# Two bias additions folded into TensorE accumulation, and GpSimd's spectral products given to VectorE

**Trace summary.** One profiled execution on the slowest core, in us unless ns is written; L12 is line 12 of the kernel. 1 busy time (PEld: TensorE's weight loads), 2 busy tenths in 40 slices (PEclk: granted clock), 3 DMA queues, 4 the chain that ended last, 5 costly groups with the idle time before them and its releaser, 6 DMA issues.

```text
span 890.2 us, 12344 instructions
## 1 busy us (share of the span) xinstructions
PE 747.5 (84%) x4400; PEld 691.5 (78%) x4400; DVE 666.1 (75%) x1007; ACT 305.6 (34%) x584; POOL 402.8 (45%) x225
## 2 busy tenths in 40 slices
PE   7787637897799959897789869897789779897788
PEld 5766536896689958896689859896689769896688
DVE  7979696669777796779687795779677886779620
ACT  1225101653036400743046400743046401732053
POOL 0201353349423781359334761369234861469043
PEclk9879768899899988998899988998899989998889
DMA  9400021001000000001000000001000100000001
GB/s 242 138 2 1 1 80 54 1 1 39 11 19 1 21 19 22 6 0 38 11 17 0 30 8 27 1 0 38 11 17 0 36 5 19 0 11 0 11 12 33
DMA packets 10049, 21.80 MB, mean 24 GB/s; under 512 B 855, under 2 KB 6851, under 8 KB 9386
## 3 DMA queue, kind: packets, MB, share of 16 engines
q1 hardware_dynamic: 9660, 20.22, 7.4%
q10 hardware_dynamic: 366, 1.27, 0.5%
HBM read 15.66 MB, written 5.80 MB: 24 GB/s over the span
## 4 chain that ended last, share of the span: by engine, by line
issue 36%; POOL 21%; DVE 17%; PE 15%; ACT 1%; POOLq 0%; DVEq 0%; ACTq 0%
POOL at L1232 7%; POOL uc L1226 4%; PE banks L522 4%; PE banks L455 3%; POOL h L1274 3%; PE banks L540 3%; DVE ln L1020 3%; DVE ln L1088 2%; POOL rs L1240 2%; DVE uc L1056 2%; POOL res L1259 2%; DVE xf L1099 2%; DVE xf L1103 2%; PE banks L483 2%; POOL rs L1244 1%
## 5 line engine op out<-in xcount | busy, mean ns | idle before, releaser
L483 PE MATMUL banks<-idft,xf 118*128 118x236 f32 x384 | 119.5, 489 | 95.0 <-DVE xf L1103 95.0
L1232 POOL TENSOR_TENSOR at<-full,at 128x354 fp32r<-128x354 f32 x112 | 156.6, 1416 | 88.1 <-ACT at L798 87.4
L483 PEld LDWEIGHTS banks<-idft,xf 118*128 118x128 f32 x384 | 101.4, 269 | 111.1 <-DVE xf L1103 83.8
L540 PE MATMUL banks<-fc,at 128*118 128x256 f32 x1152 | 147.4, 284 | 2.7 <-POOL at L1232 2.7
L540 PEld LDWEIGHTS banks<-fc,at 128*118 128x118 f32 x1152 | 140.0, 180 | 5.3 <-POOL at L1232 4.7
L522 PE MATMUL banks<-zt,fc 128*128 128x354 f32 x768 | 143.1, 345 | 0.6 <-DVE zt L1041 0.6
L522 PEld LDWEIGHTS banks<-zt,fc 128*128 128x128 f32 x768 | 135.1, 204 | 0.9 <-DVE zt L1041 0.9
L797 ACT ACTIVATE full<-banks,small 128x354 f32<-128x354 f32 x128 | 71.5, 558 | 154.9 <-POOL at L1232 103.9
L455 PE MATMUL banks<-xt,win 128*128 128x356 f32 x576 | 98.9, 329 | 0.8 <-issue 0.7
L455 PEld LDWEIGHTS banks<-xt,win 128*128 128x128 f32 x576 | 96.4, 192 | 2.2 <-issue 2.1
L1226 POOL TENSOR_TENSOR uc<-vf,kf 118x512 f32<-118x512 f32 x32 | 72.3, 2282 | 52.2 <-ACT vf L681 52.1
(11 more groups left out here) (126 smaller groups left out, 1089.2 us busy)
## 6 DMA issues: line engine op xcount, KB each, us to landing
out<-res SPq DMA_DIRECT2D x21, 236.0 KB
xp<-in_x SPq DMA_DIRECT2D x8, 588.0 KB, 4.2
setup<-in_fc_q SPq DMA_DIRECT2D x2, 1024.0 KB, 6.2
setup<-in_fc_scales SPq DMA_DIRECT2D x2, 1024.0 KB, 8.9
proj<-in_proj SPq DMA_DIRECT2D x2, 635.2 KB, 14.9
ids<-in_ids SPq DMA_DIRECT2D x8, 128.0 KB, 6.9
w<-in_w SPq DMA_DIRECT2D x1, 768.0 KB, 11.1
vf<-in_win SPq DMA_DIRECT2D x1, 768.0 KB, 17.3
```

Source lines behind the costliest of these rows:

```text
L483: o = mm(bk[:, q, k * BL:(k + 1) * BL], xf[j][:, f % 2, q, k * 128:(k + 1) * 128], idft[:, f, :], start=(f == 0 and k == 0), stop=(f == 3) ...
L540: o = mm(bk[0:T, down_bank(t), (t % 2) * D:(t % 2 + 1) * D], at[:, ap, k, (t % 3) * T:(t % 3 + 1) * T], fc2[:, wq, k, :], start=(k == 0 an ...
L1232: g.tensor_tensor(at[:, 1, u % 8, :], full[:, u % 2, :], at[:, 0, u % 8, :].bitcast(F32), ALU.subtract).then_inc(s.at_lo, 1)
```

**Timings so far.**

| | value |
|---|---|
| median of the timed runs | 891.59 us |
| the profiled execution: no time of its own is listed beside the three above; its span | 890.2 us |
| PE (TensorE matmul) busy | 747.5 us, 84% of the span, 4400 instructions |
| DVE (VectorE) busy | 666.1 us, 75%, 1007 instructions |
| POOL (GpSimd) busy | 402.8 us, 45%, 225 instructions |
| ACT (ScalarE) busy | 305.6 us, 34%, 584 instructions |
| chain that ended last, by engine | issue 36%, POOL 21%, DVE 17%, PE 15%, ACT 1% |

**Task.**

```python
h = concatenate([silu(patches @ W1 + b1) @ W2 + b2, text_embedding], axis=1)   # (8, 708, 256)
# gated long convolution, on n = layernorm(h)
x0, x1, v = split(short_conv(n @ W_in + b_in), 3)
v = v * x1
v = irfft(rfft(v) * conj(rfft(k))) + filter_bias       # causal, over the 708 rows
h = h + (v * x0) @ W_out + b_out                       # b_out: first bias of the change
# feed-forward block, on the norm of h
r = layernorm(h)
z = silu((gamma * layernorm(r) + beta) @ w1 + fc1_bias) @ w2 + fc2_bias        # fc2_bias: the second
h = h + r + 0.5 * z
```

**Change tried.** Both biases become rows of a matmul. A `ones` tile (every element -1) is the stationary operand and `biasr`, zero but for two rows that hold the negated bias in two parts, is the moving one. One such matmul closes each of the six accumulation groups of `output` and each of the six of `down`. GpSimd's two additions over 118x1536 elements, and the two semaphores that announced them, go. GpSimd's `far` and `near` products go too; VectorE computes all products of `product(i, j, d)` itself, into `ta` and `tb`. VectorE's setup gains two memsets and two small instructions; the biases are loaded to 2 partitions in place of 118.

```diff
@@ -186,7 +183,8 @@
         wout = sb("wout", [128, 2, D])
-        biases = sb("biases", [T, 2, D])
+        ones = sb("ones", [128, T], F32R)
+        biasr = sb("biasr", [128, 2, D], F32R)
         fc1 = sb("fc1", [128, 2, 2, FF], F32R)
...
@@ -295,7 +289,7 @@
         mat_loads = [(idft[lo:hi], a["idft"][lo:hi]) for lo, hi in SPREAD] + [
-            (wout[:], a["wout"]), (biases[:].rearrange("p a c -> p (a c)"), a["biases"].partition_broadcast(T))]
+            (wout[:], a["wout"]), (bias_raw, a["biases"].partition_broadcast(2))]
         TEXT, FILTER, SPECTRUM = 16 * len(text_loads), 16 * len(filter_loads), 16 * len(spectrum_loads)
...
@@ -474,7 +468,7 @@
                     pe.wait_ge(s.vf_done, 6 * i + 5)
-                pe.wait_ge(s.pw_done, 23 * i + 12 * j + 12 - j)
+                pe.wait_ge(s.pw_done, 28 * i + 14 * j + 14)
                 for q in range(NQ):
...
@@ -490,10 +484,14 @@
                     pe.wait_ge(s.y_done, 6 * i + 2 * j + 2)
+                    if j == 0:
+                        pe.wait_ge(s.bias_rows, 2)
                     for t in (2 * j, 2 * j + 1):
                             o = mm(bk[0:T, (3 + j) % 4, (t % 2) * D:(t % 2 + 1) * D],
-                                   yt[:, k, t * T:(t + 1) * T], wout[:, k, :], start=(k == 0), stop=(k == 1))
+                                   yt[:, k, t * T:(t + 1) * T], wout[:, k, :], start=(k == 0), stop=False)
+                        o = mm(bk[0:T, (3 + j) % 4, (t % 2) * D:(t % 2 + 1) * D], ones[:], biasr[:, 0, :],
+                               start=False, stop=True)
                     o.then_inc(s.o_ready, 1)
...
@@ -539,7 +537,9 @@
                                    at[:, ap, k, (t % 3) * T:(t % 3 + 1) * T], fc2[:, wq, k, :],
-                                   start=(k == 0 and (ap, wq) == PARTS[0]), stop=(k == 7 and (ap, wq) == PARTS[-1]))
+                                   start=(k == 0 and (ap, wq) == PARTS[0]), stop=False)
+                    o = mm(bk[0:T, down_bank(t), (t % 2) * D:(t % 2 + 1) * D], ones[:], biasr[:, 1, :],
+                           start=False, stop=True)
                     if t % 2:
...
@@ -857,6 +857,8 @@
+            v.memset(biasr[:].bitcast(F32), 0.0)
+            v.memset(ones[:].bitcast(F32), -1.0)
             v.memset(uc_all[HID:HID + 1, 36 * 2 * KF:36 * 2 * KF + 2 * L], 1.0).then_inc(s.memsets, 1)
...
@@ -943,7 +945,11 @@
             dve.wait_ge(s.loads_mats, MATS)
-            v.tensor_scalar(fb2, fb2, 0.5, None, ALU.mult).then_inc(s.pwr_const, 1)
+            v.tensor_copy(biasr[0:2].rearrange("p a c -> p (a c)"), bias_raw).then_inc(s.bias_rows, 1)
+            dve.wait_ge(s.bias_rows, 1)
+            v.scalar_tensor_tensor(out=biasr[0:2].rearrange("p a c -> p (a c)"),
+                                   in0=biasr[0:2].rearrange("p a c -> p (a c)").bitcast(F32), scalar=iotap[0:2, 0:1],
+                                   in1=bias_raw, op0=ALU.mult, op1=ALU.subtract).then_inc(s.bias_rows, 1)
...
@@ -1067,38 +1073,26 @@
-                base = 23 * i + 12 * j + (0, 4, 9 - j)[d]
+                base = 28 * i + 14 * j + (0, 4, 9)[d]
                 if d == 0:
                     dve.wait_ge(s.y_ready, 3 * i)
-                    dve.wait_ge(s.res_done, i)
+                    dve.wait_ge(s.res_norm_done, 6 * i)
                     dve.wait_ge(s.xt_ready, 3 * i + 3)
                 x = xf[j][:, :, d:NQ, :]
-                if d < 2:
-                    t0 = x if d == 0 else ta[:, :, 0:nq, :] if j == 0 else near
-                    t1 = tb[:, :, 0:nq, :]
-                    for part, t in ((0, t0), (1, t1)):
-                        if (j, d, part) == (1, 1, 0):
-                            continue
-                        if d and part == 1:
-                            dve.wait_ge(s.pw_done, base)
-                        v.tensor_tensor(t, bc(vf[:, j, part, 0:nq, :], 1, 2), bc(kf[:, j, d, :, :], 2, nq), ALU.mult
-                                        ).then_inc(s.pw_done, 1)
-                    n = 2 - (j == 1 and d == 1)
-                    dve.wait_ge(s.pw_done, base + n)
-                    if (j, d) == (1, 1):
-                        dve.wait_ge(s.near_done, i + 1)
-                else:
-                    t0, t1 = far[:, j, 0], far[:, j, 1]
-                    n = 0
-                    dve.wait_ge(s.far_done, 4 * i + 2 * j + 2)
+                t0 = x if d == 0 else ta[:, :, 0:nq, :]
+                t1 = tb[:, :, 0:nq, :]
+                for part, t in ((0, t0), (1, t1)):
+                    v.tensor_tensor(t, bc(vf[:, j, part, 0:nq, :], 1, 2), bc(kf[:, j, d, :, :], 2, nq), ALU.mult
+                                    ).then_inc(s.pw_done, 1)
+                n = 2
                 if d:
+                    dve.wait_ge(s.pw_done, base + 1)
                     v.tensor_tensor(x, x, t0, ALU.add).then_inc(s.pw_done, 1)
-                    n += 1
-                    dve.wait_ge(s.pw_done, base + n)
+                    n = 3
+                dve.wait_ge(s.pw_done, base + n)
                 v.tensor_tensor(x[:, 0], x[:, 0], t1[:, 1], ALU.subtract).then_inc(s.pw_done, 1)
...
@@ -1215,16 +1208,7 @@
             g.tensor_tensor(win[:, 1], win_raw, win[:, 0].bitcast(F32), ALU.subtract).then_inc(s.win_split, 1)
-            pool.wait_ge(s.pwr_const, 2)
-            pool.wait_ge(s.loads_mats, MATS)
-            def far_product(i, j):
-                pool.wait_ge(s.vf_done, 6 * i + 3 + 3 * j)
-                pool.wait_ge(s.kf_steps, 12)
-                for part in range(2):
-                    g.tensor_tensor(far[:, j, part], bc(vf[:, j, part, 0:1, :], 1, 2), bc(kf[:, j, 2, :, :], 2, 1),
-                                    ALU.mult).then_inc(s.far_done, 1)
+            pool.wait_ge(s.pwr_const, 1)
...
@@ -1254,24 +1238,7 @@
                 if back:
-                    pool.wait_ge(s.res_norm_done, 6 * i)
-                    g.tensor_tensor(res[:], res[:], bc(fb2, 1, NT), ALU.add).then_inc(s.res_done, 1)
-                if front:
-                    far_product(i, 0)
-                if back:
-                    at_low(c, 8, 13)
-                if front:
-                    far_product(i, 1)
-                    pool.wait_ge(s.pw_done, 23 * i + 12)
-                    g.tensor_tensor(near, bc(vf[:, 1, 0, 0:2, :], 1, 2), bc(kf[:, 1, 1, :, :], 2, 2), ALU.mult
-                                    ).then_inc(s.near_done, 1)
-                if back:
-                    at_low(c, 13, 16)
-                if front:
-                    pool.wait_ge(s.ln1_done, 6 * i + 6)
-                    g.tensor_tensor(h, h, bc(bout, 1, NT), ALU.add).then_inc(s.h_bias_done, 1)
+                    at_low(c, 8, 16)
```

More of the change, by code:

```diff
@@ L108, in __init__ @@
         self.gbias_done = sem("gbias_done")
+        self.bias_rows = sem("bias_rows")
         self.pwr_const = sem("pwr_const")
@@ L115, in __init__ @@
         self.h_done = sem("h_done")
-        self.h_bias_done = sem("h_bias_done")
         self.st1_done = sem("st1_done")
@@ L138, in __init__ @@
         self.vf_done = sem("vf_done")
-        self.near_done = sem("near_done")
-        self.far_done = sem("far_done")
         self.pw_done = sem("pw_done")
@@ L154, in __init__ @@
         self.res_norm_done = sem("res_norm_done")
-        self.res_done = sem("res_done")
         self.zt_ready = sem("zt_ready")
@@ L244, in program @@
         iotap = view["iota_col"][0:V, :]
-        bout, fb2 = biases[:, 0, :], biases[:, 1, :]
         ids = ids_all[0:V, 0:NTXT].bitcast(I32)
@@ L256, in program @@
         xf = (xf0, xf1)
-        near = uc_all[0:T, 2 * L:2 * L + 4 * D].rearrange("p (b q c) -> p b q c", b=2, q=2)
-        far = uc_all[0:T, 2 * L:2 * L + 8 * D].rearrange("p (j a b q c) -> p j a b q c", j=2, a=2, b=2, q=1)
         frames_in = frame_consts[0:NF, 0:V + 2 * KF + 1]
@@ L274, in program @@
         idf = ids[:, 0:FR * B]
+        bias_raw = full[0:2, :, :].rearrange("p a c -> p (a c)")[:, 0:2 * D]
         sqv = uc_all[:, 0:36 * 2 * KF].rearrange("p (g k) -> p g k", g=36)
@@ L734, in spectrum_v @@
                 if j == 0:
-                    act.wait_ge(s.pw_done, 23 * i)
+                    act.wait_ge(s.pw_done, 28 * i)
                     act.wait_ge(s.o_ready, 3 * i)
@@ L985, in norm2 @@
             def norm2(c):
-                dve.wait_ge(s.res_done, c)
+                dve.wait_ge(s.res_norm_done, 6 * c)
                 moments(c, mv2, s.st2_done, s.mv2_done)
@@ L1109, in finish @@
                 if j == 0:
-                    dve.wait_ge(s.res_done, c + 1)
+                    dve.wait_ge(s.res_norm_done, 6 * c + 6)
                 rows = res[:, 2 * j:2 * j + 2, :].rearrange("p t c -> p (t c)")
@@ L1129, in residual @@
                     if j == 0:
-                        dve.wait_ge(s.h_bias_done, i + 1)
-                        dve.wait_ge(s.res_done, i)
+                        dve.wait_ge(s.res_norm_done, 6 * i)
```

**Forecast.** The prediction took VectorE and GpSimd together to bound the kernel where the change acts. A gain of 4.5 us on each of eight items, 36 us, plus 1 us in the last gave 891.6 - 37 = 855 us, between 840 and 874.

**Outcome.** Run time went down by 8.1%.

The kernel after took 817.60 us (median of 4 runs, 816.86 to 821.15), the one before 890.69 us (median of 4 runs): 73 us less, where 37 us were forecast. The ratio is 0.9189, with a 95% interval of 0.9162 to 0.9216, so 8.1% faster; it leaves out the run of 955.24 us, a slow one, and so goes by 889.79 us for the kernel before. The profile's span fell from 890.2 to 816.2 us, by 74.0 us.

A forecast was written before the change was run, and what follows sets the result against it.

The forecast's parts named there:

- Taking turns at SBUF: In the products: GpSimd's work adds its length to VectorE's; 10.5 us of GpSimd work leaves, 4.0 us of VectorE work comes.
- the net: At the products' end: up to 6.5 us sooner per item, counted as 5.5 because part of the h addition met no VectorE work.
- Gain of 4.5 us per item: On each of eight items: products 5.5 us sooner, less 1.0 us for bias matmuls on the path; 36 us in all.
- TensorE's cost of the biases: At the products: 12 more matmuls per item cost 1.5 us, 1.0 of it on the path, since TensorE has gaps only there.
- The `res` addition in the last item: Before `finish`: this 3.49 us addition no longer precedes it; after the setup's small additions, 1 us counts.
- The first item: Not treated separately: one of eight items, each forecast to gain 4.5 us.
- The way to the other side: TensorE takes 1.5 us, low halves leave 2 of 5.5 us: 0.5 us per item, 888 us; within 2% had 0.17.

**Why the prediction was right in direction and half the size.**

**The main cause.** The kernel became 73 us faster because GpSimd no longer stops VectorE during the spectral products and, through that, because TensorE no longer stops for 5 us ahead of the second inverse and runs that inverse at full clock. Of the 9.4 us that one pass of the loop lost on average, the products give 6.1 us (37.5 to 31.4 us). The second inverse gives 3.0 us: it fell from 8.1 to 5.05 us. About 1.3 us is TensorE's clock elsewhere in the loop. The bias matmuls take 1.0 us back.

**Taking turns at SBUF: right.** The prediction said that GpSimd's work adds its own length to VectorE's, and counted 10.5 us of GpSimd work out and 4.0 us of VectorE work in. It allowed 5.5 us for the net; 6.1 us were measured. Undisturbed, in half j=1 (the second half of the frequencies), the two `far` products cost VectorE 1.2 us and `near` 1.15 us; with two such pairs that is 3.6 us, a little less than forecast. One of its readings was wrong, without harm: it called the first 118x1536 product of half j=1 (1.76 us) nearly alone. GpSimd's `near` product started 0.05 us after it, and by its length it was the one that waited: it took 3.98 us, against 2.41 us in the first item, and the second product ended 1.6 us after it. The proof needs no dependence: in the kernel after, with 6.3 us of GpSimd work added whose result nobody reads (866.30 us in all), VectorE's instructions of 118x256 took 2.44 and 3.63 us in place of 0.42 us. So it is the sharing, not waiting for results. By the Trainium skill, page "SBUF — State Buffer", section "SBUF: two separate sides", a VectorE instruction with two SBUF inputs and a GpSimd one that reads SBUF exclude each other for the whole instruction. The trace agrees: with the products moved alone (838.07 us), one of these 118x256 instructions took 3.52 us and ended 0.3 us after a GpSimd addition of 3.86 us.

**Gain of 4.5 us per item: the step that failed.** The prediction listed what is removed and added, and let every matmul keep its duration. It quoted TensorE's stop of 5.26 us ahead of the first inverse, but took stops for lost time only. The stop ahead of the second inverse (4.99 us) is followed by 24 matmuls that take 8.08 us at a granted clock of 0.60. That loss was put at nothing. The change shortens the products until TensorE arrives with next to no stop, and the same matmuls take 4.97 us at 1.00. With the kernel before unchanged but for 36 useless matmuls in that stop, the time fell to 870.65 us, 20.7 us less, seven items at about 3 us. The missed term is thus measured by itself. The span fell by 74 us, 37 more than forecast. Of these, the second inverse is 21; some 9 are clock elsewhere in the loop, 4 the products' 0.6 us a pass, and the first and the last item give 3. The Trainium skill, page "TensorE: Matmul & The Clock Gate", section "Part 1: The HAM clock gate (the "warmup" mystery)", says that idle time drops the engine to 1.2 GHz and that sustained activity brings it back; the granted clocks here, 0.60 behind the stop and 1.00 without, agree.

**The rest of the clock: also not in the prediction.** The stretch from rs (the start of the second norm's power on GpSimd) to the next products took 45.3 us before, with a mean granted clock of 0.96; after, with three more bias matmuls in it, it took 44.1 us at 1.00 in four of six items and 45.6 us at 0.96 in the other two. The `res` addition is not what counts there: with it put back (the products moved alone) the stretch still took 43.8 us at 1.00 in three of six items. Why the clock dips in one pass and not in another was not settled. The dips follow two stops of TensorE, of 1.65 and 0.65 us, which the passes without a dip have too; and filling the stop ahead of the second inverse did not cure it (45.1 to 46.6 us).

**TensorE's cost of the biases: right in size, not in place.** 1.0 us on the path was forecast, all of it at the products, where alone TensorE was said to have gaps. There it cost almost nothing: the bias matmuls of `down` ahead of the second inverse fill time in which VectorE was still at the products, but for 0.1 us. 0.7 us fall on the part behind (13.8 against 13.1 us from the products' end to rs, where the biases are matmuls and where they are not), and 0.3 us on the stretch from rs to the next products (44.1 against 43.8 us, both at a clock of 1.00).

**The `res` addition in the last item: wrong mechanism.** The prediction gave 1 us for it. It was off the path: in the chain that ended last before the change, TensorE runs from `down` straight into `up`, and the addition is not in it; GpSimd was idle for 2.93 us behind it. The last item did end 2.0 us sooner from rs on, by the clock again. In the chain of waits the first 48 matmuls of `up` there took, before:

```profile
850.55 10.65 PE banks L522 x48
```

and after:

```profile
778.49 8.02 PE banks L520 x48
```

**The first item: counted like the others.** It gave 6.4 us, where 4.5 us were forecast, and mostly from another place. Two setup instructions of VectorE that scale weights ran beside GpSimd's `near` and h addition. The chain before:

```profile
113.10 6.84 DVE setup L1190 x2
```

and after:

```profile
109.19 1.42 DVE setup L1183 x2
```

This is 5.4 us of the same sharing, in instructions that the diff never touches. The halves of the change show whose it is: with the h addition gone and `near` still on GpSimd (2.37 us) the pair took 3.62 us, with both gone 1.42 us. In sum 65.6 us come from seven passes of 9.4 us, 6.4 us from the first item and 2.0 us from the last: 74.0 us, the spans' difference.

**The way to the other side: did not happen.** The prediction's strongest rival had TensorE take the whole 1.5 us of bias matmuls and the activations' low halves, still on GpSimd, crowd into the products. The low halves do crowd VectorE (half j=0 took 18.6 us, j=1, where GpSimd is idle, 12.9 us), but they did so before as well, so nothing of the gain went there. TensorE took 1.0 of the 1.5 us, and through the clock was busy less in all.

**What to carry to other kernels.**

Where two engines stop each other, count an instruction moved off the second as its full length gained on the first, anywhere the two overlap, also in instructions that the change doesn't touch; and give work back to the first at its undisturbed duration. Then look at what TensorE does in the stretch: compare the durations of the same matmuls behind a stop and without one, because closing a stop can return clock on top: here 3.0 us a pass beside the products' 6.1 us. Gains through the clock do not add up: two changes that each close the same stop get it once.

**What the runs showed of the hardware.**

- Additional matmuls made the kernel before faster: 252 useless ones in the stops, 20.7 us less.
- A stop of 1.70 us ahead of the second inverse left it at 5.05 us with the clock at full; stops of 4.3 to 5.3 us ahead of an inverse were followed by stretches at 0.59 to 0.76, and stops of about 9.6 us by inverses of 6.7 to 8.1 us. What lies between was not run. Elsewhere in the loop the clock dipped behind stops of no more than 1.65 us, in some passes and not in others.
- A 118x256 instruction of VectorE that takes 0.42 us alone took up to 3.63 us beside one of GpSimd. In the clearest case it took 3.52 us and ended 0.3 us after GpSimd's instruction of 3.86 us.
